# Causal masks of the scores for maxima: from TensorE's matmuls to VectorE's sum with maximum

### What does this kernel compute?

```python
xq = rotary_pos_emb((x @ wq.T).reshape(B, T, 32, 16))
xk = rotary_pos_emb((x @ wk.T).reshape(B, T, 32, 16))
xv = (x @ wv.T).reshape(B, T, 32, 16)
scores = jnp.einsum('bqhd,bkhd->bhqk', xq, xk) * 16 ** -0.5
scores = jnp.where(causal[None, None], scores, -1e30)
probs = jax.nn.softmax(scores, axis=-1)
x = layernorm(x + jnp.einsum('bhqk,bkhd->bqhd', probs, xv).reshape(B, T, C) @ wo.T)
x = layernorm(x + swiglu_ffn(rms_norm(x) * ln_w))
```

### Which lines change?

The mask is no longer added by four matmuls into PSUM. A bf16 tile, `later`, of 128 x 512 holds zeros and, in its last 128 columns, the mask of the diagonal block. For each diagonal event VectorE runs, once per head, one instruction that adds the last w columns of `later` to the scores, writes the sums to a scratch in SBUF and takes the maximum of the row. The four events of a step that don't touch the diagonal keep the reduction. VectorE's loop over steps is written out. The scratch lies where the first block of the residual input is loaded later, so that load now waits until all maxima are taken.

```diff
-        hide_k = b("hide_k", [P, P + HALF_P], BF16)
+        later = b("later", [P, BLK], BF16)
...
+        scratch = [b(f"scratch{r}", [P, 2, BLK]) for r in range(2)]
...
             load_attn(0)
+            place_maxima(STEPS - 1, STEPS - 1)
+            sp.wait_ge(max_taken, STEPS * EVENTS)
             load_res(0)
-            place_maxima(STEPS - 1, STEPS - 1)
...
+            make(nc.gpsimd.affine_select(
+                out=later[:, BLK - P:], in_=later[:, BLK - P:], compare_op=ALU.is_ge, fill=MASKED,
+                base=0, pattern=[[-1, P]], channel_multiplier=1))
...
+                    own, scores = row_max[j % 2], max_ps[e % MAX_SETS]
                     dve.wait_ge(max_scores, t * EVENTS + e + 1)
-                    nc.vector.tensor_reduce(row_max[j % 2][:, c, :, qb:qb + 1], max_ps[e % MAX_SETS][:, :, 0:w],
-                                            AX.X, ALU.max).then_inc(max_taken, 1)
-
-            for t in range(SLOTS):
-                step(t, t)
-            with dve.Fori(1, STEPS // SLOTS - 1) as i:
-                for j in range(SLOTS):
-                    step(i * SLOTS + j, j)
-            for t in range(STEPS - SLOTS, STEPS):
+                    if c != qb // 4:
+                        nc.vector.tensor_reduce(own[:, c, :, qb:qb + 1], scores[:, :, 0:w], AX.X, ALU.max)\
+                            .then_inc(max_taken, 1)
+                    else:
+                        at_least(dve, max_taken, t * EVENTS + e - 1)
+                        for h in range(2):
+                            ins = nc.vector.tensor_tensor_reduce(
+                                scratch[e % 2][:, h, 0:w], scores[:, h, 0:w], later[:, BLK - w:], 1.0, 2 * MASKED,
+                                ALU.add, ALU.max, own[:, c, h, qb:qb + 1])
+                        ins.then_inc(max_taken, 1)
+
+            dve.wait_ge(small_made, MASKS_MADE)
+            for t in range(STEPS):
...
-                                          k_st[s][rows, c * BLK:c * BLK + w], start=True, stop=c != qb // 4)
-                if c == qb // 4:
-                    for part, (cols, of) in enumerate(((slice(w - P, w), slice(0, P)),
-                                                       (slice(w - HALF_P, w), slice(P, P + HALF_P)))):
-                        for h in range(2):
-                            rows = slice(h * HALF_P, (h + 1) * HALF_P)
-                            mm = nc.tensor.matmul(to[:, h, cols], pick[rows, part, :], hide_k[rows, of],
-                                                  start=False, stop=part == 1)
+                                          k_st[s][rows, c * BLK:c * BLK + w], start=True, stop=True)
```

More of the change, by code:

```diff
@@ L54 @@
 EVENTS = len(MAX_UNITS)
+MASKS_MADE = 5 + 1 + 8
 MAX_SETS = 2
@@ L203, in layer_kernel @@
         GATED_AT = b.at
-        b.at += ST * DIM * 4 * 2
+        scratch = [b(f"scratch{r}", [P, 2, BLK]) for r in range(2)]
+        b.at = GATED_AT + ST * DIM * 4 * 2
         probs = b("probs", [P, P_RING, BLK])
@@ L582, in _ @@
             make(nc.gpsimd.memset(pick[:], 0.0))
-            make(nc.gpsimd.memset(hide_k[:], 0.0))
+            make(nc.gpsimd.memset(later[:], 0.0))
             make(nc.gpsimd.memset(hide_q[:], 0.0))
@@ L587, in _ @@
             pool.wait_ge(small_made, 5)
+            make(nc.gpsimd.affine_select(
+                out=later[:, BLK - P:], in_=later[:, BLK - P:], compare_op=ALU.is_ge, fill=MASKED,
+                base=0, pattern=[[-1, P]], channel_multiplier=1))
+            pool.wait_ge(small_made, 6)
             for h in range(2):
@@ L597, in _ @@
                 make(nc.gpsimd.affine_select(
[L598 to L604, removed]
                     out=hide_q[own, 0:HALF_P], in_=hide_q[own, 0:HALF_P], compare_op=ALU.is_ge, fill=MASKED,
@@ L609, in _ @@
                     base=-HALF_P, pattern=[[1, P]], channel_multiplier=-1))
-            pool.wait_ge(small_made, 17)
+            pool.wait_ge(small_made, MASKS_MADE)
             stack_constants([3])
@@ L1268, in _ @@
             pe.wait_ge(rot_done, 4 * NBLK)
-            pe.wait_ge(small_made, 17)
+            pe.wait_ge(small_made, MASKS_MADE)
             step(0, 0, late=False, between=rest_of_v)
```

### Where does the old version spend its time?

The page is one execution under the profiler, slowest core; times in us unless marked ns, Lnnn a source line. Parts: engine busy times, 40 slices in busy tenths (PEclk is TensorE's granted clock), DMA queues, the critical chain, the costliest instruction groups (busy, mean ns, idle before and its releaser), DMA issues.

```text
span 1168.1 us, 24446 instructions
## 1 busy us (share of the span) xinstructions
PE 1112.6 (95%) x9248; PEld 795.4 (68%) x9248; DVE 751.0 (64%) x1105; ACT 515.4 (44%) x919; POOL 111.1 (10%) x214
## 2 busy tenths in 40 slices
PE   7999779999999999999999899999999999999996
PEld 5788645555555555555555688887888788888885
DVE  6554577777777777777874555656655565546444
ACT  4212106777777777777765422132313222232230
POOL 1226300000000000000000100100010000000001
PEclk9999967999999999999999899999999999999999
DMA  7676744434334434343647110011101020000000
GB/s 248 221 252 216 205 124 119 106 75 78 78 75 80 81 78 79 76 79 76 165 125 234 55 64 9 1 55 38 52 1 44 11 90 1 1 1 37 0 0 36
DMA packets 60310, 98.27 MB, mean 84 GB/s; under 512 B 9536, under 2 KB 26432, under 8 KB 60224
## 3 DMA queue, kind: packets, MB, share of 16 engines
q1 hardware_dynamic: 60224, 97.02, 30.8%
HBM read 58.46 MB, written 38.01 MB: 83 GB/s over the span
## 4 chain that ended last, share of the span: by engine, by line
PE 82%; ACT 6%; DVE 5%; DMA 3%; SPq 2%; issue 2%; POOL 1%; ACTq 0%; POOLq 0%; DVEq 0%
PE psum L1117 50%; PE psum L1223 13%; PE psum L1191 10%; ACT probs L733 6%; PE psum L1170 4%; PE psum L1200 2%; DVE row_max L900 2%; PE psum L1177 1%; DMA qk_parts<-rot_lo 1%; SPq L397 1%; DMA sum_recip<-recip 1%; PE psum L1314 1%; DMA x_raw<-xT 1%; DVE res L1011 0%; DVE x_lo L834 0%
## 5 line engine op out<-in xcount | busy, mean ns | idle before, releaser
L900 DVE TENSOR_REDUCE row_max<-psum 128x2 f32<-128x1024 f32 (+3 forms) x384 | 355.5, 955 | 112.6 <-PE psum L1177 96.9
L733 ACT ACTIVATE probs<-psum 128x512 f32<-128x512 f32 x576 | 312.6, 595 | 146.0 <-PE psum L1200 98.9
L1191 PE MATMUL psum<-q_st,k_st 50*128 50x512 f32 (+3 forms) x768 | 160.5, 437 | 17.4 <-ACT probs L733 12.2
L1223 PE MATMUL psum<-probs,v_pair 128*32 128x256 f32 (+1 forms) x2816 | 174.3, 351 | 0.0
L1170 PE MATMUL psum<-k_st,q_st 48*128 48x512 f32 (+3 forms) x768 | 157.1, 434 | 6.9 <-DVE row_max L900 6.5
L994 DVE TENSOR_TENSOR hid<-psum,hid 128x512 f32<-128x512 f32 x56 | 38.7, 691 | 152.0 <-PE psum L1117 152.0
L784 ACT ACTIVATE hid<-psum 128x512 f32<-128x512 f32 x56 | 33.5, 598 | 207.1 <-PE psum L1117 189.3
L1191 PEld LDWEIGHTS psum<-q_st,k_st 50*128 50x128 f32 x768 | 73.8, 189 | 69.2 <-ACT probs L733 58.9
L1223 PEld LDWEIGHTS psum<-probs,v_pair 128*32 128x32 f32 x2816 | 79.9, 110 | 50.7 <-ACT probs L733 12.6
L1170 PEld LDWEIGHTS psum<-k_st,q_st 48*128 48x128 f32 x768 | 75.8, 194 | 54.8 <-issue 25.4
L1117 PE MATMUL psum<-nx_hi,u_hi 128*128 128x512 f32 x224 | 87.4, 390 | 1.6 <-DVE hid L994 1.6
(11 more groups left out here) (110 smaller groups left out, 1563.4 us busy)
## 6 DMA issues: line engine op xcount, KB each, us to landing
qk_parts<-rot_hi SPq DMA_DIRECT2D x32, 512.0 KB, 5.1
q_st<-qk_parts SPq DMA_DIRECT2D x64, 192.0 KB, 4.4
k_st<-qk_parts SPq DMA_DIRECT2D x64, 192.0 KB, 4.8
qk_parts<-rot_lo SPq DMA_DIRECT2D x16, 512.0 KB, 5.7
attn_raw<-o_sb SPq DMA_DIRECT2D x64, 128.0 KB, 2.5
q_st<-m_turn SPq DMA_DIRECT2D x256, 2.0 KB
recip<-sum_recip SPq DMA_DIRECT2D x16, 256.0 KB
attn<-attn_raw SPq DMA_DIRECT2D x16, 256.0 KB
```

What stands on the lines that cost most here:

```text
L733: nc.scalar.activation(probs[:, n, :], st_ps[n % ST_RING], ACT.Exp, scale=SCALE)\
L900: nc.vector.tensor_reduce(row_max[j % 2][:, c, :, qb:qb + 1], max_ps[e % MAX_SETS][:, :, 0:w], AX.X, ALU.max).then_inc(max_taken, 1)
L1191: mm = nc.tensor.matmul(to[h], k_st[s][rows, kb * P:(kb + 1) * P], q_st[s][rows, q0 * P:(q0 + blocks) * P], start=True, stop=not cut)
L1223: mm = nc.tensor.matmul(o_ps[rows:rows + 2 * HD, cols:cols + count * P].rearrange("r (q x) -> r q x", x=P), v_pair[j % 2][:, kb, h, :], we ...
```

### How long did it take before?

| | us |
|---|---|
| device time, median of 3 | 1170.21 (1169.58 to 1171.09) |
| the profiled execution, its own time | 1169.88 |
| its span in the profile | 1168.1 |
| TensorE matmuls (PE) busy in the span | 1112.6 |
| VectorE (DVE) busy | 751.0 |
| ScalarE (ACT) busy | 515.4 |
| L900, the reductions for maxima, x384 | 355.5 |
| L1177, mask matmuls for maxima, x1024 | 68.9 |
| L1177's share of the chain that ended last | 1% of the span |
| L900's share of that chain | 2% of the span |

### Did it help?

New time over old: 0.9913, so faster.

The kernel after the change takes 1159.72 us (median of 4, 1158.60 to 1162.44) beside 1169.89 us before (median of 4). The ratio is 0.9913, with a 95% interval of 0.9892 to 0.9934: 10.2 us faster, where 18 us slower was forecast. The profiled execution of the kernel after has a span of 1156.8 us, 11.3 us less.

What follows compares the result with a forecast made beforehand. The prediction took VectorE, busy 13.5 to 14.3 us plus about a microsecond idle, to make a step of about 15.0 us: 0.6 us more, times 32, about 19 us slower. It predicted 1188 us, range 1153 to 1222.

Steps and rivals of the forecast that it cites:

- VectorE becomes the limit: Attention step: VectorE's busy time goes from 11.3 us to 13.5 to 14.3, against a TensorE need of 13.55; slower had chance 0.65.
- a microsecond idle: Attention step: VectorE still idles about a microsecond, with two PSUM sets between the engines and TensorE's fixed order; step about 15.0 us.
- 16 accumulator reads: VectorE, 16 instructions a step: non-overlapping accumulator readout estimated at 0.1 to 0.15 us each, 1.6 to 2.4 us more.
- the second fixed part: VectorE, eight maxima: splitting each reduction in two adds about 0.16 us fixed, less about 0.09 overlap; about 0.6 us a step.
- four mask matmuls cost TensorE 0.10 us: TensorE, eight of twelve maxima a step: removing the masks saves 0.8 us a step, 26 us over 32 steps if it alone bounds.
- The chain's share for the mask line: The chain of waits gives TensorE's mask matmul line only 1% of the span, about 12 us.
- The way to the other side that the forecast named: VectorE's two instructions overlap, it stays near 12 us, 0.4 to 0.8 us a step returns: about 1152 us; faster had chance 0.28.
- the later load of the residual: Residual input's load, delayed until the maxima are taken: costs at most a few microseconds once.

### Why was the prediction wrong?

The forecast was slower by 18 us; the kernel is 10.2 us faster (1159.72 against 1169.89 us, ratio 0.9913, 0.9892 to 0.9934).

**The main cause.** The attention step got 0.37 us shorter (14.34 to 13.97 us), because TensorE no longer runs three of the eight groups of mask matmuls, those that no wait follows in their part of its order. From the third of the 32 steps on this adds up to 10.1 us. The other five groups stood where TensorE waits for ScalarE's exponentials anyway, and VectorE's new instructions are on no path that sets the step. Runs show each part. With the three groups put back into the changed kernel the step was 14.34 us, that of the kernel before; with the other five put back it stayed at 13.98 us. With VectorE's masks taken away too, so that neither engine masked the maxima, its busy time fell by 0.85 us a step and the time stayed: 1160.35 us against 1159.72 us.

What the step does not explain is a few microseconds of the time. With five groups back the kernel took 1166.15 us, 6.4 us more than without them; with all eight back it took 1176.99 us, 6.6 us more than the kernel before, at the same step. The traces put such losses at the start of the attention stage and behind its last step, at a lower granted clock. Their cause is open.

**The forecast: VectorE becomes the limit, 13.5 to 14.3 us busy and a microsecond idle make a step of 15.0 us.** This is the step that failed, in two ways. The size was wrong: the forecast took 0.1 to 0.15 us for each of 16 accumulator reads, 1.6 to 2.4 us a step, as if nothing could overlap them. No row stood behind that term, and no run shows it. VectorE was busy 11.98 us in a step of 13.97 us: 0.7 us more than the 11.3 before, close to the 0.6 us that the forecast had worked out for the second fixed part alone. VectorE's timeline in the kernel after shows where the reads went:

```profile
409.53 0.08 DVE L908 DVE_READ_ACCUMULATOR2_ANT row_max<- 128x1 f32 x1
409.53 0.69 DVE L908 CUSTOM_DVE_ANT_0 scratch<-psum,later 128x512 f32<-128x512 f32 x1
410.14 0.08 DVE L908 DVE_READ_ACCUMULATOR2_ANT row_max<- 128x1 f32 x1
```

The read of the accumulator is an instruction of its own, 0.08 us long, and begins together with the next sum; a sum of 512 columns that lasts 0.69 us keeps VectorE for 0.61 us. The Trainium skill, "VectorE: DVE Perf Modes", section "Two Vector instructions with no wait between them", says that an operation which writes out its accumulator is two instructions. The trace agrees (512 sums, 512 reads).

The inference was wrong too: adding an idle microsecond to VectorE's busy time gives the step only if VectorE sets it. It does not. With both engines masking, VectorE's busy time rose from 78.6 to 83.1 of 100 us and the step was 14.35 us against 14.34 us. The profile before had pointed that way: VectorE's reductions were 2% of the chain that ended last, and its idle time in the stage ended on TensorE. The sum has a small slip as well: 15.0 us is 0.65 us over the 14.35 us read before, or 21 us in 32 steps and not 19.

**The forecast: four mask matmuls cost TensorE 0.10 us, 0.8 us a step if TensorE alone bounds it.** Right in size, wrong in worth. Three of the groups gave back 0.07 to 0.10 us each in their own part of the step, and the part behind one of them was 0.09 us shorter as well, which is not explained. In the five other places TensorE already waited for ScalarE afterwards. In one of them the wait grew from 0.17 to 0.35 us while the stretch, from one pair of scores to the next, stayed 1.36 us long. The chain's share for the mask line, 1% or about 12 us, was quoted in the forecast and then not used. A share rounded to 1% can stand for 6 to 18 us, so that it came near the 10.2 us measured is in part luck; but it was on the right side.

**What sets the step instead** is in part the loop between TensorE and ScalarE. TensorE can be no more than one pair of scores ahead of ScalarE in the three banks that hold them, and two exponentials with the handing over take 1.29 to 1.36 us. With nothing changed but ScalarE's loop over the steps, which was written out, the step fell from 13.97 to 13.66 us and the time to 1155.13 us (1153.62 to 1155.36). The parts of the step that got shorter are those in which the masks had been worth nothing.

**The way to the other side that the forecast named: the instructions overlap, VectorE stays near 12 us a step, 0.4 to 0.8 us a step comes back, about 1152 us.** This is what happened, VectorE at 11.98 us and just under the lower end, 0.37 us a step. The given chance of 0.28 for faster was low for a case whose main ground against it was an estimate with no row behind it.

**The forecast: the later load of the residual costs at most a few microseconds once.** It held. The part behind the last step took 2.3 us more. With the scratch moved aside and the load back in its old place, the last transfer of reciprocals took 6.10 instead of 8.27 us, the part behind the last step 1.9 us less, and the time was 1157.94 us, 1.8 us less, a difference within the spread of the runs.

### What carries over to other kernels?

Work taken from the engine that looks busiest is worth only what it takes from the stretches in which that engine does not wait at their end: cut a repeating step at the waits, compare the lengths of its stretches, and ask of each instruction in which one it stands. An engine at 80% busy is not the limit for that: here VectorE's reductions were 2% of the chain, its idle time ended on TensorE, and 0.7 us more work a step moved nothing. When a page of the profile prices a line by its share of the chain, weigh that share against count times duration: in this one case it said about 12 us where the count said 26, and the kernel gained 10.2.

### What did the runs show of the hardware that was not expected?

- VectorE's read of its accumulator took 83 ns (mean of 512), and where a next sum followed at once the two started in the same instant. With 128, 256, 384 and 512 columns the sum with maximum lasted 289, 421, 555 and 685 ns; a plain operation on two tensors with 512 columns, one of them in PSUM, took 691 ns in the same kernel.
- ScalarE inside its loop over the steps handed over later than with the loop written out: 1.36 against 1.29 us for a stretch of two exponentials, 0.31 us a step of 18 exponentials. The same 0.31 us appear in the kernel before and in the kernel after when ScalarE enters the loop (14.03 to 14.34 and 13.66 to 13.97 us), and not where the loop is written out. That the waits against registers cost it is not shown apart.
- TensorE's busy share said nothing of the pace: 97.1% at a step of 13.98 us with five mask groups put back, 93.2% at 14.34 us with three.
